# Packing the runs of an attention edge stage over 512 edges at once

### Which function is being tuned?

```python
K = (x @ Wk.T + bk).reshape(N, HEADS, HEAD_DIM)
V = (x @ Wv.T + bv).reshape(N, HEADS, HEAD_DIM)
Q = x.reshape(N, HEADS, HEAD_DIM)
scores = jnp.sum(K[src] * Q[dst], axis=-1) / np.sqrt(HEAD_DIM).astype(np.float32)
m = jax.ops.segment_max(scores, dst, num_segments=N)
e = jnp.exp(scores - m[dst])
denom = jax.ops.segment_sum(e, dst, num_segments=N)
attn = e / (denom[dst] + 1e-16)
messages = V[src] * attn[:, :, None]
out = jax.ops.segment_sum(messages, dst, num_segments=N)
return out.reshape(N, DIM_H) @ Wo.T + bo
```

### What was edited?

A step is packed over all its 512 edges at once. Tile t (of 4) can hold runs 1 to 128(t + 1) of the step, so its product writes a range that wide and one column more: 129, 257, 385 and 512 columns, the widest first. The last run goes to column 0, so that its place is known, and the other runs to columns 1, 2, and so on. There is one carry for each step, ScalarE evicts the columns in two pieces (511 and 1), and one store of 512 rows takes the place of two of 256. The tables of the first phase follow: `run_slot` and `tail` are counted over the step, `goes_on` has two values for each step in place of four, and the other user of the per-half places keeps them.

```diff
+def wide_of(t):
+
+    return min(P * (t + 1) + 1, ROWS)
...
-        pick, pick_ready = ph.made("pick", [P, TILES, HALF])
+        pick, pick_ready = ph.made("pick", [P, TILES, ROWS])
...
             for w in range(S):
-                begins = starts_of(nc, k, w, 0, HALVES)
+                begin = starts_of(nc, k, w, 0, 1)[0]
                 sp.wait_ge(packed_ready, w + 1)
-                for h in range(HALVES):
-                    if w or h:
-                        sp.wait_ge(placed, (w * HALVES + h) * 16)
-                    sp.dma_start(run_rows(scratch["att_runs"], begins[h], HALVES),
-                                 at(packed, w)[:, HALVES * h:HALVES * h + HALVES, :]).then_inc(placed, 16)
-            sp.wait_ge(placed, HALVES * 16 * S)
+                if w:
+                    sp.wait_ge(placed, w * 16)
+                sp.dma_start(run_rows(scratch["att_runs"], begin, TILES), at(packed, w)[:, :, :]).then_inc(placed, 16)
+            sp.wait_ge(placed, 16 * S)
...
-                for h in range(HALVES):
-                    own = flat(ps_p)[:, h * HALF:(h + 1) * HALF]
-                    new = carry[(j * HALVES + h) % 3]
-                    dve.scalar_tensor_tensor(new[:, :], held[0][:, :], half[:, j, HALVES + h:HALVES + h + 1],
-                                             own[:, HALF - 1:HALF], ALU.mult, ALU.add)
-                    done(dve.scalar_tensor_tensor(own[:, 0:1], held[0][:, :], half[:, j, h:h + 1], own[:, 0:1],
-                                                  ALU.mult, ALU.add))
-                    held[0] = new
+                new = carry[j % 3]
+                dve.scalar_tensor_tensor(new[:, :], held[0][:, :], goes_on[:, j, 1:2], ps_p[:, 0:1], ALU.mult, ALU.add)
+                done(dve.scalar_tensor_tensor(ps_p[:, 1:2], held[0][:, :], goes_on[:, j, 0:1], ps_p[:, 1:2],
+                                              ALU.mult, ALU.add))
+                held[0] = new
...
                     for t in range(TILES):
-                        dve.tensor_scalar(at(pick, j)[:, t, 0:HALF - 1], k.place_row[:, 0:HALF - 1],
+                        wide = wide_of(t)
+                        dve.tensor_scalar(at(pick, j)[:, t, 1:wide], k.place_row[:, 0:wide - 1],
                                           at(row, j)[:, RUN_SLOT * TILES + t:RUN_SLOT * TILES + t + 1].bitcast(F32), None,
                                           ALU.is_equal)
-                    dve.tensor_copy(at(pick, j)[:, :, HALF - 1], values(at(row, j), TAIL)).then_inc(pick_ready, 1)
+                    dve.tensor_copy(at(pick, j)[:, :, 0], values(at(row, j), TAIL)).then_inc(pick_ready, 1)
...
-                    act.activation(at(att, j)[:, :], flat(ps_p), ACT.Identity, bias=k.bv[:, :]).then_inc(att_ready, 1)
+                    act.activation(at(att, j)[:, 0:ROWS - 1], ps_p[:, 1:ROWS], ACT.Identity, bias=k.bv[:, :])
+                    act.activation(at(att, j)[:, ROWS - 1:ROWS], ps_p[:, 0:1], ACT.Identity, bias=k.bv[:, :]
+                                   ).then_inc(att_ready, 1)
...
-                    for t in range(TILES):
-                        h = t // HALVES
-                        ins = pe.matmul(flat(ps_p)[:, h * HALF:(h + 1) * HALF], at(pv, j)[:, t, :], at(pick, j)[:, t, :],
-                                        start=(t % HALVES == 0), stop=(t % HALVES == HALVES - 1))
+                    for t in reversed(range(TILES)):
+                        wide = wide_of(t)
+                        ins = pe.matmul(ps_p[:, 0:wide], at(pv, j)[:, t, :], at(pick, j)[:, t, 0:wide],
+                                        start=(t == TILES - 1), stop=(t == 0))
                     ins.then_inc(pack_done, 1)
```

More of the change, by code:

```diff
@@ L426, in prepare @@
         tail = ph.sb("tail", [S, ROWS])
-        halves = ph.sb("halves", [S, 2 * HALVES])
+        goes_on = ph.sb("goes_on", [S, 2])
         places_made, search_made, part_made = ph.sem("places_made"), ph.sem("search_made"), ph.sem("part_made")
@@ L483, in _ @@
             sp.dma_start(scratch["starts"], starts_tab[:, :]).then_inc(starts_stored, 16)
-            sp.dma_start(scratch["halves"], halves[:, :]).then_inc(stored, 16)
+            sp.dma_start(scratch["goes_on"], goes_on[:, :]).then_inc(stored, 16)
             sp.dma_start(scratch["col_tab"], col_tab[:, :, :]).then_inc(stored, 16)
@@ L633, in _ @@
                 half = slice(h * HALF, (h + 1) * HALF)
[L634 to L641, removed]
+                end = dve.tensor_scalar(place_last[:, half], runs[:, half], runs[:, h * HALF:h * HALF + 1], 1.0,
+                                        ALU.subtract, ALU.add)
+            dve.tensor_scalar(tail[:, :], runs[:, :], runs[:, ROWS - 1:ROWS], None, ALU.is_equal)
+            dve.tensor_scalar(goes_on[:, 0:1], first[:, 0:1], -1.0, 1.0, ALU.mult, ALU.add)
+            done(dve.tensor_scalar(run_slot[:, :], runs[:, :], runs[:, 0:1], 1.0, ALU.subtract, ALU.add))
+            dve.tensor_tensor(place_last[:, :], place_last[:, :], last[:, :], ALU.mult)
+            done(dve.tensor_tensor(goes_on[:, 1:2], goes_on[:, 0:1], tail[:, 0:1], ALU.mult))
             done(dve.tensor_scalar(inv_deg[:, :], inv_deg[:, :], carry[:, 1, RELS:RELS + 1], None, ALU.max))
@@ L1080, in attention_edges @@
         idx, idx_in = ph.sb("idx", [P, S, 2 * TILES], I32), ph.sem("idx_in")
-        half, half_in = ph.sb("half", [P, S, 2 * HALVES]), ph.sem("half_in")
+        goes_on, goes_on_in = ph.sb("goes_on", [P, S, 2]), ph.sem("goes_on_in")
         hs, hs_in = ph.loaded("hs", [P, TILES, D])
@@ L1130, in attention_edges @@
              "den_back_col", "weight_turned", "factor_spread"))
-        ps_hs, ps_hd, ps_k, ps_v, ps_p, ps_r = (ph.ps(n) for n in ("hs", "hd", "k", "v", "p", "r"))
+        ps_hs, ps_hd, ps_k, ps_v, ps_r = (ph.ps(n) for n in ("hs", "hd", "k", "v", "r"))
+        ps_p = ph.ps("p", (D, ROWS))
         ps_s, ps_x = ph.ps("s", (P, ROWS)), ph.ps("x", (P, ROWS))
@@ L1154, in _ @@
             sp.dma_start(idx[:, :, :], scratch["idx"].rearrange("p (s c) -> p s c", s=S)).then_inc(idx_in, 16)
-            sp.dma_start(half[:, :, :].rearrange("p s c -> p (s c)"),
-                         scratch["halves"].rearrange("s c -> (s c)").partition_broadcast(P)).then_inc(half_in, 16)
+            sp.dma_start(goes_on[:, :, :].rearrange("p s c -> p (s c)"),
+                         scratch["goes_on"].rearrange("s c -> (s c)").partition_broadcast(P)).then_inc(goes_on_in, 16)
             for w in range(S):
-                begins = starts_of(nc, k, w, 0, HALVES)
+                begin = starts_of(nc, k, w, 0, 1)[0]
                 sp.wait_ge(packed_ready, w + 1)
-                for h in range(HALVES):
-                    if w or h:
-                        sp.wait_ge(placed, (w * HALVES + h) * 16)
-                    sp.dma_start(run_rows(scratch["att_runs"], begins[h], HALVES),
-                                 at(packed, w)[:, HALVES * h:HALVES * h + HALVES, :]).then_inc(placed, 16)
-            sp.wait_ge(placed, HALVES * 16 * S)
+                if w:
+                    sp.wait_ge(placed, w * 16)
+                sp.dma_start(run_rows(scratch["att_runs"], begin, TILES), at(packed, w)[:, :, :]).then_inc(placed, 16)
+            sp.wait_ge(placed, 16 * S)
         @block.gpsimd
@@ L1197, in _ @@
             dve.tensor_copy(head_win[:, GH - HEADS:GH], k.heads[:, ::HEAD_DIM]).then_inc(consts_ready, 1)
-            dve.wait_ge(half_in, 16)
+            dve.wait_ge(goes_on_in, 16)
             held = [carry[2]]
@@ L1411, in _ @@
                     if j >= 6:
-                        act.wait_ge(placed, (j - 5) * HALVES * 16)
+                        act.wait_ge(placed, (j - 5) * 16)
                     act.activation(at(packed, j)[:, :, :], ps_r[:, :, :], ACT.Copy).then_inc(packed_ready, 1)
@@ L2728 @@
     scratch["att_runs"] = table("att_runs", (R + ROWS, D))
-    scratch["halves"] = table("halves", (S, 2 * HALVES))
+    scratch["goes_on"] = table("goes_on", (S, 2))
     scratch["sum"] = table("sum", (R + ROWS, D))
```

### What did one profiled run look like?

The page is one execution under the profiler, slowest core; times in us unless marked ns, Lnnn a source line. Parts: engine busy times, 40 slices in busy tenths (PEclk is TensorE's granted clock), DMA queues, the critical chain, the costliest instruction groups (busy, mean ns, idle before and its releaser), DMA issues. The chain is left out here.

```text
span 5553.0 us, 78447 instructions
## 1 busy us (share of the span) xinstructions
PE 3832.7 (69%) x16966; PEld 2540.9 (46%) x16966; DVE 3883.1 (70%) x12531; ACT 1958.3 (35%) x4351; POOL 3037.0 (55%) x2764
## 2 busy tenths in 40 slices
PE   2767744332799996699755578878566798888830
PEld 1545533332477775544455566667422343333310
DVE  4766658884588876756655556666498788888756
ACT  1555523332122222255555522222166333333310
POOL 3666627776776600000377768888700677777730
PEclk9998865555899999999877779898799899999965
DMA  8666657774666627966676667777599111111149
GB/s 291 141 140 145 144 143 234 219 214 149 177 184 180 182 57 228 303 206 210 213 224 213 214 141 131 130 129 132 95 346 321 37 32 37 40 42 44 45 159 366
DMA packets 912565, 921.62 MB, mean 166 GB/s; under 512 B 164711, under 2 KB 615031, under 8 KB 912111
## 3 DMA queue, kind: packets, MB, share of 16 engines
q1 hardware_dynamic: 528378, 525.51, 32.9%
q10 hardware_dynamic: 251957, 246.40, 13.1%
q0 software_dynamic: 131904, 146.31, 13.0%
HBM read 525.03 MB, written 426.96 MB: 171 GB/s over the span
## 5 line engine op out<-in xcount | busy, mean ns | idle before, releaser
L689 POOL DMA_INDIRECT at_first_table<-n_h,n_first_edge x784 | 803.0, 1024 | 1124.8 <-POOLq L688 937.5
L2582 PE MATMUL e_m<-e_by_rel,rel_w 128*128 128x512 f32 x1568 | 718.3, 613 | 0.0
L678 POOL DMA_INDIRECT e_xs<-x_table,e_idx x392 | 377.1, 962 | 421.1 <-POOLq L677 307.1
L678 POOL DMA_INDIRECT e_x<-x,e_idx x392 | 410.3, 1047 | 247.6 <-POOLq L677 176.9
L678 POOL DMA_INDIRECT e_hs<-h_table,e_idx x392 | 420.7, 1073 | 176.4 <-POOLq L677 92.0
L2496 DVE SCALAR_TENSOR_TENSOR e_by_rel<-e_y,e_part_t 128x512 f32<-128x512 f32 x784 | 476.2, 679 | 32.6 <-PE e_y L2597 25.5
L689 POOL DMA_INDIRECT rel_sum_table<-e_res,scat_placed x392 | 396.7, 1012 | 149.6 <-POOLq L677 71.4
L2582 PEld LDWEIGHTS e_m<-e_by_rel,rel_w 128*128 128x128 f32 x1568 | 302.8, 199 | 346.1 <-issue 346.1
L970 PE MATMUL n_m<-n_mean,n_pick 128*128 128x129 f32 x784 | 204.8, 442 | 343.4 <-DVE n_pick L1035 343.4
L268 ACT ACTIVATE e_norm_std<-e_norm_moments,eps 128x4 f32<-128x4 f32 x196 | 58.3, 297 | 977.9 <-DVE e_norm_moments L260 977.9
L292 ACT ACTIVATE n_h<-n_x,n_norm_shift,n_norm_rstd 128x128 f32<-128x128 f32 x684 | 280.8, 482 | 311.0 <-issue 245.1
(11 more groups left out here) (398 smaller groups left out, 10133.0 us busy)
## 6 DMA issues: line engine op xcount, KB each, us to landing
x_table<-n_x ACTq DMA_DIRECT2D x244, 256.0 KB
n_x<-x_table SPq DMA_DIRECT2D x244, 256.0 KB
mean_runs_table<-e_packed SPq DMA_DIRECT2D x196, 130.0 KB
n_mean<-mean_runs_table SPq DMA_DIRECT2D x392, 65.0 KB
at_first_table<-zero ACTq DMA_DIRECT2D x1, 25088.0 KB, 85.4
e_edge<-edge128T SPq DMA_DIRECT2D x98, 256.0 KB
e_keep<-col_tab_table SPq DMA_DIRECT2D x196, 128.0 KB
n_x<-x SPq DMA_DIRECT2D x98, 256.0 KB
```

The lines of the kernel that those rows point to most:

```text
L678: pool.indirect_dma_start(out=tile[:, t, :], out_offset=None, in_=table, in_offset=bass.IndirectOffsetOnAxis(ap=idx[:, col + t:col + t + 1 ...
L689: pool.indirect_dma_start(out=table, out_offset=bass.IndirectOffsetOnAxis(ap=idx[:, t:t + 1], axis=0), in_=tile[:, t, :], in_offset=None, ...
L2582: ins = pe.matmul(flat(at(ps_m, u - 6)), k.rel_w[:, r, :], at(by_rel, u - 6)[:, r, :], start=(r == 0), stop=(r == RELS - 1))
```

### What were the times without the change?

| what | before |
|---|---|
| median of 3 runs | 5549.26 us (5548.88 to 5553.06) |
| span of the profiled execution, and its own time | 5553.0 us, 5553.06 us |
| TensorE matmul busy | 3832.7 us (69%) |
| VectorE busy | 3883.1 us (70%) |
| ScalarE busy | 1958.3 us (35%) |
| GpSimd busy | 3037.0 us (55%) |
| packing products run from, to | 1516.9 to 2110.6 us |

### What was predicted before the run?

TensorE was taken to bound the steps beside the front, and a packing-carry-eviction loop the last 31; 29 + 8 - 2 = +35 us gave 5584 us, range 5570 to 5598 us.

### Faster or slower?

About level: a run takes 0.44% more time than it did.

| what | after |
|---|---|
| median of 5 runs | 5567.91 us (5567.41 to 5583.9) against 5548.88 us (5538.29 to 5553.06) for the kernel before beside it |
| ratio to the kernel before | 1.0044, 95% interval 1.0031 to 1.0057 |
| span of the profiled execution | 5566.0 us |

The kernel became slower by 0.44%, about 24 us by that ratio; the two medians lie 19 us apart.

A forecast was written before the change was run, and what follows sets the result against it.

The forecast's parts named there:

- TensorE sets the pace while front and back both run, and 259 columns cost it 0.44 us a step: Packing beside the front, up to n = 97: TensorE busy 117.71 of 120 us; packing grows from 1.73 to 2.17 us.
- So 67 steps give +29 us: Packing steps with the front running: 0.44 us more in each, none hidden, adds 29 us.
- TensorE has no idle time to hide it in: Steps with the front running: TensorE, busy 117.71 of 120 us, cannot absorb the added 0.44 us a step.
- In the last 31 steps a loop through packing, carry and eviction sets the pace, +0.27 us a step: Back alone, 4.38 us a step: 0.44 more packing, about 0.2 second eviction, 0.37 less carry; +8 us in all.
- the 0.37 us of the forecast: Back alone: time between the two carry pairs of a step, which the change was to save.
- One store in place of two shows only behind the last step, 2 us: Store queue: one store takes chained waits away that TensorE doesn't wait for; an estimated 2 us saved at the end.
- The rival: the store chain or the carry loop sets the pace everywhere: All 98 packing steps: not TensorE's columns; 0.37 us saved in each gives 5513 us; faster by over 0.2% given 0.04.
- 29 + 8 - 2: Whole change: 29 us with the front running, 8 us in the last 31 steps, 2 us saved behind the last.

### Why was the forecast right in direction and too high in size?

The forecast was 5584 us, slower by 35; measured were 5567.91 us and a ratio of 1.0044, slower by about 24 us. The direction was right, and so was the price of the columns in an ordinary step. The total was 11 us too high by that ratio (16 by the medians, which lie 19 us apart), and the median lies 2 us below the low end of the range.

The cause of the loss is TensorE's columns. Packing over 512 edges multiplies 1283 columns a step in place of 1024, and TensorE has hardly any idle time there. With 256 more columns a step added to the kernel before, and nothing else changed, the time rose by 0.64%, about 35 us; with the changed kernel cut back to 1024 columns (part of the sums left out), and all else as changed, it was 0.22% faster than before. The two together give the measured outcome: in the stretch from the first packing to the next phase they are +34.9 and -13.3 us, and the change as a whole is +22.3 us.

Step by step:

- *TensorE sets the pace while front and back both run, and 259 columns cost it 0.44 us a step.* Right. Packing went from 1.73 to 2.17 us, and an ordinary step from 6.11 to 6.55 us, at a granted clock of 1.00 (2.4 GHz). For f32 columns the Trainium skill, FP8 and Floating Point Precision, section TensorE Precision Notes, gives four passes through the array for true FP32. The trace agrees: 256 added columns took 0.43 us, which is 4 x 256 cycles at 2.4 GHz.
- *So 67 steps give +29 us.* Too high: the first 66 grew by 23.7 us. The failed step is "TensorE has no idle time to hide it in". A busy share of 98% (117.71 of 120 us) was read as no idle time, and the missing 2% sit mostly in the steps, one of 14, in which TensorE waits for VectorE's softmax weights (1.15 us in one of them). In four such steps the columns cost nothing (with the columns alone added they stayed at 8.76 us), and the lost carry pair (two VectorE operations of one column) gave 0.38 us back (8.76 to 8.38; made twice, 8.75 again). The 59 ordinary steps grew by 25.6 us in all and the four shrank by 1.5 us. The other three, in which TensorE had waited for ScalarE (0.39 and 0.48 us in two of them), come to -0.3 us.
- *In the last 31 steps a loop through packing, carry and eviction sets the pace, +0.27 us a step.* The loop was right and its terms nearly so: the usual step went from 4.36 to 4.56 us, +0.20, as the second eviction adds 0.15 us and not 0.2. With the pair of VectorE operations for the carry made twice the usual step was 4.93 us, the 0.37 us of the forecast. What failed is that it sets the pace in all 31: the stretch grew by 2.9 us, not 8, since six of the steps became shorter. The 25 others grew by 6.0 us. Five of the six shrank by 1.1 us together; with the columns alone added they had grown by 0.08 us at most. The sixth, in which weights are made, went from 10.32 to 8.38 us, and most of that is TensorE's clock, which the forecast didn't count. In the kernel before, TensorE waited 2.02 us there, and behind the wait the granted clock was 0.50 (1.2 GHz). With the columns alone added the wait was 1.59 us, the clock stayed at 1.00, and the step took 8.76 us, 1.56 us less. The shorter carry chain gave the other 0.38 us. Each kernel was profiled once, so it isn't shown that the clock falls there in every execution.
- *One store in place of two shows only behind the last step, 2 us.* Right in place, small in size; the 2 us came from no row. With two stores a step put back, the 97 steps together stayed to 0.2 us and the end grew by 3.3 us. In all, the end became 4.3 us shorter; what the other 1.0 us is stays open.
- *The rival: the store chain or the carry loop sets the pace everywhere.* Not so. The store chain sets it in none of the steps. The carry pair counts in the last 31 steps, and before them in the steps in which weights are made.

The sum as measured is 23.7 + 2.9 - 4.3 = +22.3 us, against the forecast of 29 + 8 - 2.

What wasn't tried: the second eviction taken away by itself. Its 0.15 us is read from the timeline. The runs agree by difference: with 1024 columns the changed kernel's usual step is 4.13 us against 4.36 before, and -0.23 is the 0.37 us of the carry pair less 0.14.

### What carries over to other kernels?

Count the streamed columns of a matrix product before merging two small products into ranges that grow: handing over one carry fewer saved 0.37 us on a path that rarely bound, while 25% more columns cost 0.44 us on the engine that nearly always did. Where an engine is 98% busy, look for where the last 2% sit. If they are waits in a few steps of a period, added work is free in those steps as long as it fits into the wait, and the price per ordinary step must not be multiplied by all of them. Look also at TensorE's granted clock behind a long wait: in one step here the lower clock cost 1.56 us.

### What did the runs show of the hardware?

The cost of f32 columns was the same however they were cut: four products of 256 columns take 1.73 us, products of 512, 257, 129 and 126 columns 1.74 us, and those of 512, 385, 257 and 129 columns 2.17 us, 1.69 to 1.70 ns a column in each case. The spacing of the products on TensorE showed no price for short or odd widths.

TensorE's clock can fall behind a single wait. In the one step of the last 31 in which weights are made, the six kernels' waits were 2.02 us (before), 1.64 (changed, with 1024 columns), 1.59 (256 more columns), 1.58 (carry pair twice) and 1.21 us (changed, and with two stores). The granted clock was 0.50 behind the first two and 1.00 behind the others, in one execution of each.
